# A graph-attention and mixture-of-experts kernel: the order of POOL's work in a block, W2 read where it lies, results stored by partition

**Trace summary.** How to read it: one execution, slowest core, us unless ns; L and a number is a source line. 1 busy time by engine, 2 the same in 40 slices (tenths; PEclk the granted TensorE clock), 3 DMA queues, 4 the chain that set the end, 5 groups by cost and what they waited for, 6 DMA issues and landing times.

```text
span 542.5 us, 16908 instructions
## 1 busy us (share of the span) xinstructions
PE 481.6 (89%) x5307; PEld 428.1 (79%) x5307; DVE 416.3 (77%) x1167; ACT 338.1 (62%) x802; POOL 276.6 (51%) x345
## 2 busy tenths in 40 slices
PE   5764999999999999999999999978999999999970
PEld 4443799998898988889888899867888878888850
DVE  3897568888989888898888987864777666777626
ACT  3797666766656666666666657304777667777620
POOL 7896105335072451724517245162777777777740
PEclk8799799999999999999999999998999999999995
DMA  9990776564845548435263329413333333322139
GB/s 343 208 160 0 283 256 235 227 212 164 319 143 214 207 166 313 152 126 196 102 243 134 136 82 422 158 37 80 90 87 92 83 93 87 78 54 52 32 77 301
DMA packets 44555, 87.43 MB, mean 161 GB/s; under 512 B 6683, under 2 KB 36728, under 8 KB 39788
## 3 DMA queue, kind: packets, MB, share of 16 engines
q1 hardware_dynamic: 38668, 79.89, 45.9%
q0 software_dynamic: 5344, 6.91, 4.0%
q10 hardware_dynamic: 512, 0.23, 0.1%
HBM read 74.14 MB, written 16.96 MB: 168 GB/s over the span
## 4 chain that ended last, share of the span: by engine, by line
PE 40%; DVE 25%; issue 13%; POOL 10%; DMA 3%; DVEq 3%; ACT 3%; SPq 2%; POOLq 0%; ACTq 0%
PE score L623 8%; DVE plo L1009 6%; PE acc L738 4%; DVE big L948 4%; PE route L751 4%; PE score L751 4%; POOL xs L510 3%; PE acc L641 3%; PE acc L645 3%; PE score L620 3%; PE acc L643 3%; PE spare L738 3%; PE score L730 2%; POOL yt L543 2%; POOL w_sb L463 2%
## 5 line engine op out<-in xcount | busy, mean ns | idle before, releaser
L623 PE MATMUL score<-big 128*128 (+1 forms) x1014 | 159.2, 275 | 0.0
L853 ACT ACTIVATE p<-score 128x512 f32<-128x512 f32 x169 | 100.9, 597 | 77.2 <-PE score L623 60.0
L543 POOL DMA_INDIRECT yt<-big x115 | 112.6, 979 | 44.2 <-ACT big L902 26.5
L641 PE MATMUL acc<-fx,phi 128*128 128x129 f16 x676 | 124.6, 220 | 8.2 <-DVE plo L1009 8.2
L1009 DVE TENSOR_TENSOR plo<-p,phi 128x512 f16<-128x512 f32 x169 | 118.8, 709 | 13.9 <-ACT phi L854 9.7
L645 PE MATMUL acc<-fx,plo 128*128 128x129 f16 x676 | 124.8, 222 | 0.0
L643 PE MATMUL acc<-fx,phi 128*128 128x128 f16 x676 | 124.2, 219 | 0.0
L854 ACT ACTIVATE phi<-score 128x512 f16<-128x512 f32 x169 | 100.5, 595 | 0.0
L620 PE MATMUL score<-idm,big 128*128 128x128 bf16 x676 | 93.5, 220 | 0.0
L623 PEld LDWEIGHTS score<-big 128*128 128x128 f16 x1014 | 85.8, 99 | 4.1
L641 PEld LDWEIGHTS acc<-fx,phi 128*128 128x128 f16 x676 | 66.4, 98 | 20.9 <-DVE plo L1009 12.2
(11 more groups left out here) (156 smaller groups left out, 868.7 us busy)
## 6 DMA issues: line engine op xcount, KB each, us to landing
big<-adj_in SPq DMA_DIRECT2D x26, 1664.0 KB, 7.0
w_sb<-w_in SPq DMA_DIRECT2D x8, 1032.0 KB, 9.8
big<-xs SPq DMA_DIRECT2D x115, 65.0 KB, 1.8
xs<-padrow SPq DMA_DIRECT2D x1, 4160.0 KB, 31.4
big<-w_in SPq DMA_DIRECT2D x1, 3328.0 KB, 10.3
w_sb<-yt SPq DMA_DIRECT2D x4, 512.0 KB, 6.2
yt<-big POOLq DMA_INDIRECT x115, 2.2
big<-w_in SPq DMA_DIRECT2D x1, 1664.0 KB, 14.5
```

The source lines that it names most:

```text
L543: pool.indirect_dma_start(out=yt[:, :], out_offset=bass.IndirectOffsetOnAxis(ap=xg[:, c, D:D + 1].bitcast(i32), axis=0), in_=ys[:, c, :], ...
L623: last = mm(o, qk[:, a, cols], qk[:, c, ds(b * 256, 256)], start=False, stop=(n == 2 and j == 1), skip_group_check=True)
L641: mm(acc[odd][:, i, 0:D + 1], phi[:, r, w], fx[:, t, D:FXC], start=(t == 0 and i == 0), stop=False, skip_group_check=True)
L853: A(p32[:, r, :], score[r][:, :], ACT.Exp)
```

**Starting point.**

| what | before |
|---|---|
| time, median of 3 | 545.0 us (544.25 to 545.55) |
| the profiled execution, its own time | 544.4 us |
| its span | 542.5 us |
| PE busy in the span | 481.6 us, 89% |
| DVE busy | 416.3 us, 77% |
| ACT busy | 338.1 us, 62% |
| POOL busy | 276.6 us, 51% |

**Reference program.**

```python
f = layernorm(x)                                   # x: 3327 x 128, adj: 3327 x 3327
q, k = normalize(f @ Wq.T), normalize(f @ Wk.T)
att = softmax(where(adj > 0, k @ q.T, -9e15), axis=1)
prop = att @ f                                     # rows without a neighbour keep f
x = x + 0.5 * prop + 0.5 * f
z = layernorm(x)
logits = z @ Wr + br                               # 64 experts
top, idx = top_k(logits, 2); gates = softmax(top)
for e in range(64):                                # hidden width 256
    y = relu(z @ W1[e] + b1[e]) @ W2[e] + b2[e]
    out += combine[:, e] * y
x = x + out
```

**Patch.** POOL's body of a block issues two of the four scatters, then the variance's power and the destinations, then the other two scatters, and then copies the payload. In the last block too the earlier block's scatters are now divided in this way, where all four came last. SP loads the first four row numbers of the table ahead of its wait for the scatters. PE reads W2 of a tile's expert from where it was loaded, at an address from its own registers, which it fills from the table once per turn of 12 tiles; DVE's copy of W2 and its waits are gone. Results in `yt` lie in the order (partition, tile) and no longer (tile, partition), so a partition's rows are contiguous when they are loaded back; the padding row is written by a DMA early on and not by a memset late. PE's filler matmuls ahead of the expert tiles are 48, not 36.

```diff
@@ -304,6 +302,14 @@
             turn(TURNS, REST)
 
 
+        def load_results(eng):
+            for k in range(RING):
+                eng.wait_ge(ysc_s[k], (TURNS + (k < REST)) * 16)
+            for h, (t0, t1) in enumerate(CHUNKS):
+                for c in range(2):
+                    src = yt[c * NPAD:(c + 1) * NPAD, :].rearrange("(p t) d -> p t d", t=TILES)
+                    eng.dma_start(y_sb[c][:, t0:t1, :], src[:, t0:t1, :]).then_inc(y_in_s[h][c], 16)
+
         def wait_scattered(eng, it, c):
             if not isinstance(it, int) or it > 0:
                 eng.wait_ge(ysc_s[c], it * 16)
@@ -374,32 +383,28 @@
             load_w2(K1 + last, 2 * NPAD)
 
             sp.wait_ge(tab_s, 1)
+            row_regs = entry_registers(sp, "row")
+            first = load_entries(sp, row_regs, P, 4, XS_ROWS - P)
             for c in range(2):
                 sp.wait_ge(scat_s[c], 64 * (BLOCKS // 2 + (1 - c)))
-            row_regs = entry_registers(sp, "row")
 
             def load_turn(it, n):
                 for c0 in range(0, n, 4):
                     some = min(4, n - c0)
-                    rows = load_entries(sp, row_regs[c0:], it * RING + (P + c0), some, XS_ROWS - P)
+                    if isinstance(it, int) and it == 0 and c0 == 0:
+                        rows = first
+                    else:
+                        rows = load_entries(sp, row_regs[c0:], it * RING + (P + c0), some, XS_ROWS - P)
                     for c in range(c0, c0 + some):
                         wait_scattered(sp, it, c)
                         sp.dma_start(xg[:, c, :], xs[ds(rows[c - c0], P), :]).then_inc(xg_s[c], 16)
 
             expert_tiles(sp, load_turn)
 
-            for c in range(RING):
-                sp.wait_ge(ysc_s[c], (TURNS + (c < REST)) * 16)
-            sp.wait_ge(ypad_s, 1)
-            for h, (t0, t1) in enumerate(CHUNKS):
-                whole = min(t1, TILES - 1)
-                for c in range(2):
-                    src = yt[c * NPAD:(c + 1) * NPAD, :].rearrange("(t p) d -> p t d", p=P)
-                    sp.dma_start(y_sb[c][:, t0:whole, :], src[:, t0:whole, :]).then_inc(y_in_s[h][c], 16)
-                    if t1 == TILES:
-
-                        sp.dma_start(y_sb[c][0:112, t1 - 1, :], src[0:112, t1 - 1, :]).then_inc(y_in_s[h][c], 16)
-                        sp.dma_start(y_sb[c][112:127, t1 - 1, :], src[112:127, t1 - 1, :]).then_inc(y_in_s[h][c], 16)
+            sp.wait_ge(hp_s, FTILES + 2)
+            sp.wait_ge(w1s_s, FTILES)
+            sp.wait_ge(ypad_s, 32)
+            load_results(sp)
             for h, (t0, t1) in enumerate(CHUNKS):
                 sp.wait_ge(out_s, h + 1)
                 sp.dma_start(out[:, t0:t1, :], x_sb[:, t0:t1, :]).then_inc(st_s, 16)
@@ -445,7 +450,7 @@
             link(pool.memset(padrow[:, :], 0.0))
             link(pool.iota(iota_e[:, :], [[1, N_EXP]], base=0, channel_multiplier=0,
                            allow_small_or_imprecise_dtypes=True))
-            link(pool.iota(dest[:, :, :], [[NPAD, 2], [P, TILES]], base=0, channel_multiplier=1))
+            link(pool.iota(dest[:, :, :], [[NPAD, 2], [1, TILES]], base=0, channel_multiplier=TILES))
             link(pool.iota(tok[:, :], [[P, TILES]], base=0, channel_multiplier=1,
                            allow_small_or_imprecise_dtypes=True))
             link(pool.iota(srow[:, :], [[0, 1]], base=0, channel_multiplier=1,
@@ -492,20 +497,22 @@
                 pool.wait_ge(pstep_s, e * 4 + 3)
                 pool.tensor_tensor(r2[:, :], ve2[:, :], m_half[:, 0:2], ALU.pow).then_inc(r2_s, 1)
 
-            def payload(e, odd):
+            def destinations(e, odd):
 
                 pool.tensor_copy(pay[:, odd, :, :, D:D + 1].bitcast(i32),
                                  dest[:, :, ds(e * 2, 2)].rearrange("p c t -> p t c")[:, :, :, None])\
                     .then_inc(pstep_s, 1)
+
+            def payload(e, odd):
                 at_once(pool)
                 pool.wait_ge(z_s, e + 1)
                 pool.tensor_copy(pay[:, odd, :, 1, 0:D], pay[:, odd, :, 0, 0:D]).then_inc(pay_s, 1)
 
-            def scatters(e, odd):
+            def scatters(e, odd, tiles=(0, 1)):
                 at_once(pool)
                 pool.wait_ge(pos_s, e + 1)
                 pool.wait_ge(pay_s, e + 1)
-                for t in range(2):
+                for t in tiles:
                     for c in range(2):
                         pool.indirect_dma_start(
                             out=xs[:, :], out_offset=bass.IndirectOffsetOnAxis(ap=posi[:, odd, t, c:c + 1], axis=0),
@@ -721,7 +729,7 @@
             for c in range(2):
                 last = mm(score[1][0:1, P * c:P * c + P], tv[:, c:c + 1], id32[:, :], start=True, stop=True)
             last.then_inc(tr_s, 1)
-            stay_awake(*idle, 36)
+            stay_awake(*idle, 48)
 
 
             def transpose_tile(it, c):
@@ -748,21 +755,25 @@
                 elif not isinstance(it, int) or it > 0:
                     pe.wait_ge(ys_s[c - 2 + RING], it)
                 for h in range(2):
-                    last = mm(yp[c % 2][:, 0:D], ht[:, c % 2, h, :], w2s[:, c % 3, P * h:P * h + P],
+                    last = mm(yp[c % 2][:, 0:D], ht[:, c % 2, h, :], w2_sb[:, ds(e * HID + P * h, P)],
                               start=(h == 0), stop=(h == 1))
                 last.then_inc(yp_s, 1)
 
+            pe.wait_ge(tab_s, 1)
+            pe.wait_ge(w2_in_s, 7 * 16)
+            expert_regs = entry_registers(pe, "pe_expert")
             transpose_tile(0, 0)
             transpose_tile(0, 1)
             hidden(0, 0)
 
 
             def tiles_turn(it, n):
+                experts = load_entries(pe, expert_regs, it * RING, -(-n // 4) * 4, N_EXP - 1)
                 for c in range(n):
                     for ahead, stage in ((2, transpose_tile), (1, hidden)):
                         if n == RING or c + ahead < n:
                             stage(it + (c + ahead) // RING, (c + ahead) % RING)
-                    results(it, c)
+                    results(it, c, experts[c])
 
             expert_tiles(pe, tiles_turn)
 
@@ -1183,18 +1193,11 @@
                 V.tensor_scalar(ht[:, c % 2, 1, :], hp[c % 2][1][:, 0:P], w1s[:, c % 2, HID + 1:HID + 2], 0.0,
                                 ALU.add, ALU.max).then_inc(h1_s, 1)
 
-            def pick_w2(it, c, e):
-                if not isinstance(it, int) or it * RING + c >= 3:
-                    dve.wait_ge(yp_s, it * RING + c)
-                V.tensor_copy(w2s[:, c % 3, :], w2_sb[:, ds(e * HID, HID)]).then_inc(w2s_s, 1)
-
             expert_regs = entry_registers(dve, "expert", RING + 4)
             first = load_entries(dve, expert_regs, 0, 4, N_EXP - 1)
             pick_w1(0, 0, first[0])
             pick_w1(0, 1, first[1])
-            pick_w2(0, 0, first[0])
             relu(0, 0)
-            pick_w2(0, 1, first[1])
             pick_w1(0, 2, first[2])
```

More of the change, by code:

```diff
@@ L165, in gnn_moe_program @@
         ht = p32f[:, 6 * P + 4:10 * P + 4].rearrange("p (s h n) -> p s h n", s=2, h=2)
-        w2s = phi[:, 0:3, :].rearrange("p r n -> p (r n)").bitcast(fp32).rearrange("p (s n) -> p s n", s=3)
         rings = big[:, 5 * NPAD:]
@@ L214, in gnn_moe_program @@
         lgb_s = sem("logits_biased")
-        ypad_s = sem("y_padding_made")
+        ypad_s = sem("y_padding_written")
         stats_s = sem("stats_made")
@@ L267, in gnn_moe_program @@
         w1s_s = sem("w1_picked")
-        w2s_s = sem("w2_picked")
         hp_s = sem("hidden_made")
@@ L343, in _ @@
               .then_inc(padw_s, 16)
+            for c in range(2):
+                sp.dma_start(yt[c * NPAD + N_TOK:(c + 1) * NPAD, :], padrow[0:NPAD - N_TOK, 0:D])\
+                  .then_inc(ypad_s, 16)
             W1P = N_EXP * W1C // 8
@@ L519, in body @@
                 residual(e, hurry)
-                if behind and not hurry:
-                    scatters(e - 1, 1 - odd)
+                if behind:
+                    scatters(e - 1, 1 - odd, (0,))
                 second_norm(e, odd)
@@ L525, in body @@
                     pool.wait_ge(scat_s[odd], (e - odd) * 32)
+                destinations(e, odd)
+                if behind:
+                    scatters(e - 1, 1 - odd, (1,))
                 payload(e, odd)
-                if hurry:
-                    scatters(e - 1, 1 - odd)
             body(0, 0, again=False, behind=False)
@@ L740, in hidden, with results @@
                 last.then_inc(hp_s, 1)
-            def results(it, c):
-                pe.wait_ge(w2s_s, it * RING + (c + 1))
+            def results(it, c, e):
                 pe.wait_ge(h0_s, it * RING + (c + 3))
@@ L1169, in _ @@
             dve.wait_ge(w1_in_s, 128)
-            dve.wait_ge(w2_in_s, 7 * 16)
             def pick_w1(it, c, e):
@@ L1206, in tiles_turn @@
                         relu(it + (c + 1) // RING, (c + 1) % RING)
-                    if n == RING or c + 2 < n:
```

(3 more changed lines are left out.)

**Effect.** New time over old: 0.9741, so faster.

The changed kernel takes 531.15 us (median of 4 runs, 530.14 to 531.72), the kernel before 545.27 us (4 runs, 544.25 to 545.83). The ratio is 0.9741, with a 95% interval from 0.9719 to 0.9763: 14.1 us less. The profiled execution of the changed kernel took 530.14 us, its span is 528.2 us.

What follows compares the result with a forecast made beforehand. VectorE and TensorE together were taken to bound the attention blocks, POOL's scatters the expert phase. From 545.0 us, 9 for the blocks, 1 for the handover and 2 for the tail came off: 533.0 us, range 527.5 to 539.0.

Steps and rivals of the forecast that it cites:

- The attention blocks: VectorE's 1.51 us wait for POOL's power goes; 0.75 us per block returns at TensorE, eleven blocks give 8 us.
- The power was also expected 3 us earlier: In attention blocks, with the power after the second scatter, it ends about 3 us earlier and VectorE need not wait.
- The last block: The last attention block, put at perhaps 1 us more beside the 8 us of eleven blocks.
- the handover: Before the expert phase: the register load ahead of the wait and earlier scatters bring about 1 us, a rough estimate.
- SP's register load ahead of its wait: At the handover, expected with the earlier scatters to bring about 1 us together.
- the last four scatters: At the handover, earlier scatters were expected with the register load to bring about 1 us together.
- the sum: The forecast for the whole kernel: 545.0 - 9 - 1 - 2 = 533.0 us.
- The expert loop: Expert phase: POOL's scatters set 1.28 us per tile, the W2 copy is off this path, 115 tiles keep their time.
- The feared way to a slower kernel: Expert phase: TensorE's register loads and addresses stretch tiles from 1.28 to 1.42 us, costing 16 us, 549 us; slower: 0.04.
- The tail: Loading results back in 4 KB rows: first chunk about 1.3 us sooner, about 1 us of gaps closed, about 2 us.

**Why the prediction was right, and which term was too small.**

**The attention blocks, the main cause.** The prediction said that POOL issued two more scatters ahead of its power though the moments were ready, that VectorE waited for it 1.51 us a block, and that half of that, 0.75 us, would come back, as TensorE would then limit; 9 us in all. The mechanism is shown. With POOL's old order put back alone the changed kernel took 541.77 us and VectorE waited 1.51 us a block again; with the new order alone put into the kernel before, that kernel went from 544.29 to 533.22 us and the wait was gone. Most of the 14.1 us gained, then, comes from the order of POOL's work: ten block periods went from 226.54 to 214.82 us, 11.7 us less.

The term was too small: 1.17 us a block, not 0.75 (and ten full blocks, not eleven). The failed step is that TensorE was taken for the next limit once half of the wait had come back. The period followed VectorE instead: in two blocks its wait for the power fell by 3.02 us, its busy time rose by 0.72 us, the rest of its idle time stayed (2.41 and 2.40 us), and the two blocks were 2.31 us shorter. With the power after the third scatter the wait was 0.78 us a block, VectorE's busy time in two blocks 0.86 us above that before, and the same account gives 0.60 us, as measured. TensorE's busy time in two blocks fell along with the period, from 43.76 of 45.33 us to 42.82 of 43.02, so it was no fixed length that would have stopped the gain halfway. It is busy 99.5% of a block now; whether it also holds the pace there is not shown.

The power was also expected 3 us earlier. From POOL's first product with the guard in a block, which marks the block here, to the copy behind the power it was 9.24 us (294.53 - 285.29) before and 6.83 us (282.86 - 276.03) after, 2.4 us less. That was enough, as VectorE needed 1.51.

**The last block** was put at perhaps 1 us, **the handover** at 1 us. Together they gave 0.06 us, 46.05 us before and 45.99 after from the last block's mark to the second scatter of results. In the last block VectorE's wait fell from 2.39 to 0.16 us, but VectorE then stood waiting for exponentials (0.82, 0.63 and 1.58 us), so the wait seems not to have been on the path there. SP's register load ahead of its wait did what was forecast. The chain of waits shows the end of the last scatter's transfer and the first load's issue, first before, then after:

```profile
364.58 2.27 DMA xs<-pay,posi
...
366.92 0.52 SPq L324
...
367.73 0.35 SPq L387
```

```profile
353.69 2.35 DMA xs<-pay,posi
...
356.20 0.34 SPq L400
...
359.88 0.86 issue
```

From the landed transfer to the first load's issue it was 0.88 us (364.58 + 2.27 to 367.73) and is 0.16 us now. But the last four scatters, which were expected earlier, began 0.64 us later after the last block's mark (31.13 against 30.49 us), and TensorE's own register load, which falls into the last row, put 0.86 us ahead of the first results. Even the 0.06 us owes something to the clock: before, TensorE's granted clock was 0.59 from 372 to 376 us and the second scatter of results came 2.32 us after the first; in the changed kernel, around its first expert tiles, it was 1.00 and 1.34 us. With POOL's old order put back alone, also at a clock of 1.00 around these tiles, this stretch took 45.42 us. So no gain of the new order shows in the last block.

That the sum came within 1.9 us of the measured time is in part luck: the full blocks gave 3.7 us more than the 8 us put down for them, and the last block and the handover 2 us less.

**The expert loop** was forecast unchanged, with TensorE's registers fitting under POOL's pace: 145.10 us before from the second to the last scatter of results, 144.70 after, and 144.99 with VectorE's copies of W2 put back. The feared way to a slower kernel, a tile stretched to 1.42 us, didn't come: the tiles still go at 1.28 us each (144.70 / 113).

**The tail** was put at 2 us and gave 2.3 (21.08 to 18.80 us from the last scatter). The split was off: the first sum starts 0.45 us sooner after the first issue (3.87 against 4.32 us), not 1.3. The gaps of 0.51, 0.27 and 0.19 us that stood before three of the later sums are gone, which is the 1 us forecast for them, and the rest came from what follows the sums. In the kernel with only POOL's old order put back, whose tail is the changed one, this stretch took 20.28 us, so single executions vary here by more than a microsecond; the four kernels with the new tail have 19.4 us in the mean, the two with the old tail 21.3.

**What to carry to other kernels.**

Two engines that both look near their limit, here TensorE busy 97% and VectorE 88% of two blocks, needn't be two limits. Follow the named waits back (TensorE waited for VectorE, and VectorE for POOL), and check what the middle engine would give by its waits and its busy time over a whole period. A short operation that another engine waits for belongs ahead of long issues that nobody waits for, as soon as its input is there; here one place later in the queue cost 8.6 us in ten blocks. A copy of 34 us on an engine off the path may go or stay.

**What the runs showed of the hardware that was not expected.**

POOL's order changed the length of VectorE's operations. In one block of the changed kernel (timeline):

```profile
285.41 1.02 DVE L959 TENSOR_SCALAR big<-big 128x1664 bf16<-128x1664 int32 x1
...
286.55 0.93 POOL L509 COPY pay<-pay 128x256 f32<-128x256 f32 x1
287.15 1.86 DVE L959 TENSOR_SCALAR big<-big 128x1664 bf16<-128x1664 int32 x1
287.46 0.66 POOL L482 TENSOR_TENSOR g_sb<-fx 128x256 f32 x1
```

The same conversion of a mask half takes 1.02 us beside a scatter and 1.86 us beside POOL's copy and sum; POOL's copy takes 0.93 us here and 0.46 us in the kernel before, where it met no conversion; the power takes 1.41 us beside VectorE's low parts and a conversion, and 0.72 us where VectorE stood waiting. Over two blocks the mean conversion went from 1308 to 1360 ns (8 of them) and the mean low part from 700 to 716 ns (26 of them), 0.4 us each; this is where VectorE's 0.36 us a block went that the gain lost. With the new order alone in the kernel before they are 1361 and 717 ns, so it is the order that does it. The Trainium skill's page "SBUF — State Buffer", section "Who interferes with whom", says that VectorE and POOL share a pair of ports: a VectorE operation with two inputs in SBUF, as the low part has, contends with a POOL operation that reads SBUF, and one in a two-port mode contends with POOL's in any case; there, whoever issues first holds the pair and the other is blocked. The trace agrees in direction; in which mode the conversion ran and which operation held the ports is not visible in it.

TensorE's clock fell to the lower level, 1.2 GHz, around the first expert tiles in some executions and not in others: before, the granted clock was 0.59 in the mean from 372 to 376 us, after TensorE had stood idle 1.93 us ahead of the first tile; with the new order alone it was 0.72 from 360 to 366, after 1.99 us, while the changed kernel's stood at 1.00, after 0.53 us. The kernel with the W2 copies had the same 48 filler matmuls as the changed kernel and still showed 0.72, after 1.54 us, so the longer filler alone doesn't settle it. Nor does the idle time: with the power after the third scatter TensorE stood idle 0.63 us there and the clock fell to 0.64 all the same.
